# Attention scores in 32x64 tiles, two score tiles of a run copied by ScalarE, and the value transfers issued by GpSimd

## What was changed

- Scores: the 64-row product of a half tile of keys becomes two accumulating products of 32 rows (`dims`), each in 32x64 tiles, and the scores of two steps are interleaved over all eight such tiles. `q_set` and `k_set` have a new layout for that, with even query tiles in two partition groups and odd ones in the other two; their transfers are 16 of 64 KB for each head.
- In steps 3 and 5 of each run ScalarE copies the scores from PSUM to SBUF without the bias, and VectorE then takes the maximum of the copy. Tiles 3 and 5 are among those whose bias is the same in a whole row.
- The transpositions take two tiles in one instruction. ScalarE takes both exponentials of a double in its even step, with the evictions of the pieces between them.
- PV runs in two doubles of a run (14 and 18 blocks of keys) instead of three (5, 13 and 14). Pieces write whole banks of `o_ps`, and which piece is in which double moves.
- `v_set` is one buffer for both heads and is laid out by rotation: seven transfers a unit, issued by GpSimd between the residual additions, instead of 32 issued by SyncE. They wait for the last PV of the unit before (step 6).
- `wout_gated` is one buffer instead of two; the steps of the second norm move by one.

```diff
--- before.py
+++ after.py
 SCORE_RING = 4
-EXP_LAG = 1
+SLOTS = 2
 T_LAG = 2
 QUAD = 32
 QUADS = P // QUAD
 KEY_BLOCKS = T // QUAD
 RUN_COLS = QT * QUAD
-
-
-PV_STEPS = {2: (1, 0, 5), 4: (1, 5, 18), 6: (1, 18, 32), 10: (0, 0, 5), 12: (0, 5, 18), 14: (0, 18, 32)}
-
-PIECES = ((0, "v", 0, 0), (0, "v", 1, 0), (0, "q", 0, 1), (2, "y", 0, -1), (2, "y", 1, -1),
-          (8, "q", 1, 1), (8, "k", 0, 1), (8, "k", 1, 1), (10, "y", 2, -1), (10, "y", 3, -1))
-FIRST_PIECES = (("q", 0), ("q", 1), ("k", 0), ("k", 1))
+V_TRANSFERS = 2 * QUADS - 1
+
+
+COPIED = (3,5,)
+
+PV_STEPS = {4: (1, 0, 7), 6: (1, 7, 16), 12: (0, 0, 7), 14: (0, 7, 16)}
+
+PIECES = ((0, "v", 0, 0, 0), (0, "v", 1, 1, 0), (2, "y", 0, 2, -1), (2, "y", 1, 3, -1),
+          (8, "q", 0, 0, 1), (8, "q", 1, 1, 1), (8, "k", 0, 2, 1),
+          (10, "k", 1, 0, 1), (10, "y", 2, 1, -1), (10, "y", 3, 3, -1))
+FIRST_PIECES = (("q", 0, 0), ("q", 1, 1), ("k", 0, 2), ("k", 1, 3))
+
+LAST_PIECES = ((STEPS, "y", 0, 2), (STEPS, "y", 1, 3), (STEPS + 4, "y", 2, 2), (STEPS + 4, "y", 3, 3))
+LAST_PV = STEPS + 2
+def copied_by_act(u, s):
+
+    return s % QT in COPIED
+
...
-        q_set = [sbuf(f"q_set{a}", [P, T]) for a in range(2)]
-        k_set = [sbuf(f"k_set{a}", [P, HALF]) for a in range(2)]
-        v_set = [sbuf(f"v_set{a}", [P, QUADS, QT, DH]) for a in range(2)]
-
-        s_ps = ctx.enter_context(nc.psum_tensor("s_ps", [P, 2, T], F32))
+
+        q_set = [sbuf(f"q_set{a}", [P, 2, HALF]) for a in range(2)]
+        k_set = [sbuf(f"k_set{a}", [P, 2, HALF]) for a in range(2)]
+
+        v_set = sbuf("v_set", [P, QUADS, 2, QT, DH])
+
+        s_ps = ctx.enter_context(nc.psum_tensor("s_ps", [P, SLOTS, T], F32))
...
                 def place_qk(n, a):
-                    rows = slice(DH * a, DH * a + DH)
-                    sync.wait_ge(qk_staged, 4 * n + 4)
-                    sync.sem_inc(sync_passed, 1)
-                    if not (isinstance(n, int) and n == 0):
-                        sync.wait_ge(scored, STEPS * n - (QT if a == 0 else 0))
-                    for half in range(2):
-                        sync.dma_start(q_set[a][DH * half:DH * half + DH, :],
-                                       stage[rows, 0, :]).then_inc(qk_placed[a], 16)
-                    for half in range(2):
-                        sync.dma_start(k_set[a][DH * half:DH * half + DH, :],
-                                       stage[rows, 1, half * HALF:(half + 1) * HALF]).then_inc(qk_placed[a], 16)
-
-                def place_v(n, a):
-                    if a == 0:
-                        sync.wait_ge(v_staged, 2 * n + 2)
-                        sync.sem_inc(sync_passed, 1)
-                    if not (isinstance(n, int) and n == 0):
-                        sync.wait_ge(pv_done, 2 * n - 1 + a)
-                    for quad in range(QUADS):
-                        for block_of_tile in range(QUADS):
-                            sync.dma_start(v_set[a][QUAD * quad:QUAD * quad + QUAD, block_of_tile, :, :],
-                                           v_stage[QUAD * block_of_tile:QUAD * block_of_tile + QUAD, a, :, :]
-                                           ).then_inc(v_placed[a], 16)
+                    for what in range(2):
+                        for side in range(2):
+                            if a == 0:
+
+                                count = 4 * n + (2 if what == 0 else 3 + side)
+                                if what == 1 or side == 0:
+                                    sync.wait_ge(qk_staged, count)
+                                    sync.sem_inc(sync_passed, 1)
+                            if (what, side) == (0, 0) and not (isinstance(n, int) and n == 0):
+
+                                for slot in range(SLOTS):
+                                    sync.wait_ge(scored[slot], 4 * (QT * n - (SLOTS * 2 if a == 0 else 0)))
+                            for quad in (range(2 * side, 2 * side + 2) if what == 0 else range(side, QUADS, 2)):
+                                for dims in range(2):
+                                    rows = slice(DH * a + QUAD * dims, DH * a + QUAD * dims + QUAD)
+                                    own = slice(QUAD * quad, QUAD * quad + QUAD)
+                                    if what == 0:
+                                        tiles = stage[rows, 0, :].rearrange("p (i r k) -> p r i k", r=2, k=P)[:, side]
+                                        sync.dma_start(q_set[a][own, dims, :].rearrange("p (i k) -> p i k", k=P),
+                                                       tiles).then_inc(qk_placed[a], 16)
+                                    else:
+                                        sync.dma_start(k_set[a][own, dims, :],
+                                                       stage[rows, 1, side * HALF:(side + 1) * HALF]
+                                                       ).then_inc(qk_placed[a], 16)
...
+                def place_v(n):
+                    pool.wait_ge(v_staged, 2 * n + 2)
+                    pool.sem_inc(pool_passed, 1)
+                    if not (isinstance(n, int) and n == 0):
+                        pool.wait_ge(pv_done, 8 * 2 * n)
+                    for turn in range(QUADS):
+                        edge = QUAD * turn
+                        nc.gpsimd.dma_start(v_set[edge:P, turn, :, :, :],
+                                       v_stage[0:P - edge, :, :, :]).then_inc(v_placed, 16)
+                        if turn > 0:
+                            nc.gpsimd.dma_start(v_set[0:edge, turn, :, :, :],
+                                           v_stage[P - edge:P, :, :, :]).then_inc(v_placed, 16)
...
                         residual(n - 1, 0)
+                    if n > 0:
                         residual(n - 1, 1)
+                    place_v(n)
...
-                    evict(k, what, i, 0, regions[k % 2], 0)
+                    if s < STEPS and copied_by_act(u, s + 1):
+                        g = STEPS * u + s + 1
+                        r = (s + 1) % SCORE_RING
+                        act.wait_ge(scored[(s + 1) % SLOTS], 4 * (QT * u + s // 2) + 4)
+                        if live(u, s + 1 - SCORE_RING):
+                            act.wait_ge(turned, g - SCORE_RING + 1)
+                        nc.scalar.activation(scores[:, r, :], s_ps[:, (s + 1) % SLOTS, :], ACT.Copy).then_inc(copied, 1)
+
+                    if s < STEPS:
+                        exponential(u, s)
+                    for piece in pieces_at(u, s):
+                        evict(*piece)
+                    if s < STEPS:
+                        exponential(u, s + 1)
...
+                def smallest(u, s):
+                    if copied_by_act(u, s):
+                        r = s % SCORE_RING
+                        dve.wait_ge(copied, copies(u, s))
+                        nc.vector.tensor_reduce(low[:, r:r + 1], scores[:, r, :], axis=AX.X, op=ALU.max,
+                                                negate=True).then_inc(largest, 1)
+                        return
+                    g = STEPS * u + s
+                    a, qt, r = s // QT, s % QT, s % SCORE_RING
+                    if s % QT == 0:
+                        dve.wait_ge(strip_ready[a], u // B + 1)
+                    if live(u, s - SCORE_RING):
+                        dve.wait_ge(turned, g - SCORE_RING + 1)
+                    dve.wait_ge(scored[s % SLOTS], 4 * (QT * u + s // 2) + 4)
+                    dve.sem_inc(dve_passed, 1)
+                    first = min((QT - 1 - qt) * P, CORNER)
+                    nc.vector.tensor_tensor_reduce(
+                        out=scores[:, r, :], in0=s_ps[:, s % SLOTS, :], in1=strip[a][:, first:first + T],
+                        scale=-1.0, scalar=BIG, op0=ALU.add, op1=ALU.min,
+                        accum_out=low[:, r:r + 1]).then_inc(biased, 1)
+
+                def turn(u, i):
+                    if not live(u, i) or i >= STEPS:
+                        return
+
+                    dve.wait_ge(exped, STEPS * u + i + 2)
+                    run = (i % STEPS) // QT
+                    if i % QT == 0 and live(u, i - STEPS):
+                        dve.wait_ge(pv_done, 8 * (2 * (u - 1) + run + 1))
+                    nc.vector.transpose(p_turned[:, run, i % QT:i % QT + 2, :].rearrange("p s k -> p (s k)"),
+                                        scores[:, i % SCORE_RING:i % SCORE_RING + 2, :].rearrange("p s k -> p (s k)")
+                                        ).then_inc(turned, 2)
+
...
-                def score(u, t):
-                    g = STEPS * u + t
-                    a, qt = t // QT, t % QT
-                    if t % QT == 0:
-                        pe.wait_ge(qk_placed[a], 64 * u + 64)
-                    if live(u, t - 2):
-                        pe.wait_ge(biased, g - 1)
-                    for h in range(2):
-                        rows = slice(DH * h, DH * h + DH)
-                        last = nc.tensor.matmul(s_ps[:, t % 2, h * HALF:(h + 1) * HALF],
```

(154 more changed lines are left out.)

139 lines of the change are left out of this document (49 added, 90 removed).

## The program it belongs to

```python
h = layernorm(x) * (1 + ca) + sa
q, k, v = split(h @ w_qkv.T)                          # (b, 16 heads, 1024, 64)
scores = einsum('bhid,bhjd->bhij', q, k) * 64 ** -0.5
rel = arange(t)[None, :] - arange(t)[:, None] + (t - 1)
scores = scores + rel_bias[rel].transpose(2, 0, 1)    # rel_bias has 255 rows, an index beyond them takes the last
attn = softmax(scores, axis=-1)
out = einsum('bhij,bhjd->bhid', attn, v) @ w_out.T
x = x + ga * out
h = layernorm(x) * (1 + cb) + sb
x = x + gb * fp4_ffn(h)                               # gated, 352 hidden channels, blockwise fp4 rounding
```

## Baseline

| | before |
|---|---|
| median time | 1562.62 us (3 runs, 1562.42 to 1562.63) |
| profiled execution, time / span | 1561.68 us / 1559.9 us |
| mean granted TensorE clock of the profiled execution | 0.969 of full speed |
| TensorE matmul busy | 1455.5 us (93%) |
| VectorE busy | 1392.4 us (89%) |
| ScalarE busy | 933.4 us (60%) |
| GpSimd busy | 516.7 us (33%) |
| DMA moved | 148.95 MB, 90237 packets |

### Its profile

One profiled execution on the slowest core, in us unless ns is written; L12 is line 12 of the kernel. 1 busy time (PEld: TensorE's weight loads), 2 busy tenths in 40 slices (PEclk: granted clock), 3 DMA queues, 4 the chain that ended last, 5 costly groups with the idle time before them and its releaser, 6 DMA issues. The chain is left out here.

```text
span 1559.9 us, 52409 instructions
## 1 busy us (share of the span) xinstructions
PE 1455.5 (93%) x20997; PEld 897.5 (58%) x20997; DVE 1392.4 (89%) x1971; ACT 933.4 (60%) x1555; POOL 516.7 (33%) x490
## 2 busy tenths in 40 slices
PE   6799999999999999999999999999999999874677
PEld 3356656566666565665665656666656565552565
DVE  7599999999999999999999999999999999997996
ACT  4466666666666666666666666666666666652342
POOL 4312232223222322123222322232223322456865
PEclk8799999999999999999999999999999999997897
DMA  6444444444444443444444444444444444410000
GB/s 191 110 102 102 109 118 105 100 106 111 104 108 103 104 104 92 94 109 107 101 104 113 116 101 100 106 114 108 100 98 106 100 96 93 99 29 1 7 20 28
DMA packets 90237, 148.95 MB, mean 95 GB/s; under 512 B 22208, under 2 KB 35712, under 8 KB 90192
## 3 DMA queue, kind: packets, MB, share of 16 engines
q1 hardware_dynamic: 88208, 143.43, 39.0%
q0 software_dynamic: 1840, 4.52, 0.9%
q10 hardware_dynamic: 144, 0.39, 0.1%
HBM read 9.85 MB, written 4.19 MB: 9 GB/s over the span
## 5 line engine op out<-in xcount | busy, mean ns | idle before, releaser
L696 ACT ACTIVATE scores<-scores,low 128x1024 f32<-128x1024 f32 x512 | 587.5, 1148 | 301.0 <-DVE low L729 301.0
L729 DVE CUSTOM_DVE_ANT_0 scores<-s_ps,strip 128x1024 f32<-128x1024 f32 x512 | 619.1, 1209 | 131.3 <-PE s_ps L841 118.0
L739 DVE STREAM_TRANSPOSE p_turned<-scores 128x1024 f32<-128x1024 f32 x512 | 634.9, 1240 | 0.0
L841 PE MATMUL s_ps<-k_set,q_set 64*128 64x512 f32 x2048 | 534.3, 629 | 14.2 <-DVE low L729 7.4
L859 PE MATMUL o_ps<-p_turned,v_set 32*64 32x256 f32 x16384 | 517.6, 380 | 11.5 <-ACT y_out L681 11.5
L859 PEld LDWEIGHTS o_ps<-p_turned,v_set 32*64 32x64 f32 x16384 | 372.0, 132 | 214.1 <-issue 110.8
L604 POOL TENSOR_TENSOR y_out<-y_out,row_inv 128x512 f32<-128x512 f32 x128 | 133.1, 1040 | 725.9 <-ACT y_out L681 725.9
L841 PEld LDWEIGHTS s_ps<-k_set,q_set 64*128 64x128 f32 x2048 | 172.6, 188 | 216.2 <-issue 130.9
L607 POOL TENSOR_TENSOR x_sb<-x_sb,y_out 128x512 f32<-128x512 f32 x128 | 164.5, 1285 | 10.1
L819 PEld LDWEIGHTS o_ps<-wout_gated,o_t 128*128 128x128 f32 x1024 | 119.1, 191 | 50.2 <-issue 47.2
L826 PE MATMUL o_ps<-hT,w_pair 128*128 (+1 forms) x512 | 130.0, 397 | 7.6 <-issue 6.0
(11 more groups left out here) (115 smaller groups left out, 715.5 us busy)
## 6 DMA issues: line engine op xcount, KB each, us to landing
v_set<-v_stage SPq DMA_DIRECT2D x1024, 64.0 KB, 2.0
q_set<-stage SPq DMA_DIRECT2D x128, 256.0 KB, 3.7
h_unit<-hT SPq DMA_DIRECT2D x32, 512.0 KB, 3.3
k_set<-stage SPq DMA_DIRECT2D x128, 128.0 KB, 3.7
x_sb<-x_in SPq DMA_DIRECT2D x4, 512.0 KB, 6.9
corner_up<-bias_t SPq DMA_DIRECT2D x1, 2048.0 KB, 10.1
corners<-corner SPq DMA_DIRECT2D x1, 2048.0 KB, 7.5
strip<-corners POOLq DMA_DIRECT2D x16, 128.0 KB, 2.9
```

Of the source, the lines that this page charges most:

```text
L696: nc.scalar.activation(scores[:, r, :], scores[:, r, :], ACT.Exp, scale=-1.0, bias=low[:, r:r + 1], accum_out=row_sum[:, i:i + 1]).then_in ...
L729: nc.vector.tensor_tensor_reduce(out=scores[:, r, :], in0=s_ps[:, s % 2, :], in1=strip[a][:, first:first + T], scale=-1.0, scalar=BIG, op0 ...
L739: nc.vector.transpose(p_turned[:, run, i % QT, :], scores[:, i % SCORE_RING, :]).then_inc(turned, 1)
L841: last = nc.tensor.matmul(s_ps[:, t % 2, h * HALF:(h + 1) * HALF], q_set[a][rows, qt * P:(qt + 1) * P], k_set[a][rows, :], start=True, sto ...
```

## Timing with the edit

Faster: a run takes 1.6% less time than it did.

The changed kernel takes 1536.9 us (median of 4, 1535.5 to 1540.6) against 1562.5 us: a ratio of 0.9842, 95% interval 0.9823 to 0.9862. It is 25.6 us faster, where 57.6 us were forecast.

What follows compares the result with a forecast made beforehand. TensorE was taken as the bound, its unit falling from 42 to 39.8 us; with 0.4 us given back for uneven steps, 1.8 us a unit, 58 us over 32 units, gave 1505 us, range 1455 to 1570 us.

Steps and rivals of the forecast that it cites:

- TensorE is the bound in the kernel before.: Steady state of the kernel before: TensorE busy for 41.79 us of a 42 us unit, VectorE for 38.17 us.
- A unit is 42 us.: One unit, two heads of a pair in 16 steps, was taken as 42 us, over 32 units.
- Scores in the values' tiles save 1 us a unit, the values straight behind them take 7.5 us a run; a unit of TensorE is 39.8 us.: TensorE: scores 0.12 us less for each of eight pairs; pairs 7.5, values 7.5, projection 4.9 us a half unit.
- VectorE saves part of a fixed share and stays just under TensorE at 36.5 us.: One transposition for two tiles saves part of a fixed share of 1.24 us eight times; VectorE estimated at 36.5 us.
- The strongest way to slower is the late values, 3 us a unit.: Undoubled v_set: 15 us of transfers between steps 6 and 12 overrun the window; 43.2 us a unit, about 1600 us; slower 0.16.
- uneven steps: Three pieces and their evictions on ScalarE in steps 8 and 10; should give back 0.4 us of a unit's saving.

## Afterwards

### Why the prediction was right in direction and wrong in size

Mid-kernel is the stretch from 170 to 1221 us, and the length of a unit is the mean of 27 units there.

The main cause of the measured outcome: with the change TensorE can do a unit in 38.8 us instead of 41.59, and the changed kernel let only 1.09 of these 2.8 us through (40.50 us). Two other parts of the change, the transposition of two tiles in one instruction and the values that are sent late, took back 1.7 us a unit. With both undone the kernel took 1490.9 us with units of 38.82 us. What each cost depends on the order in which they are undone. With the values alone sent earlier the units were 39.72 us: 0.78 us for the values, then 0.90 us for the transposition. With the short transpositions alone they were 39.95 us: 0.55 us for these, then 1.13 us for the values.

- **"TensorE is the bound in the kernel before."** Right: in mid-kernel it was busy for 1045.4 of 1051 us.
- **"A unit is 42 us."** Mis-sized. 42 us was the length of the window asked for, not a period. The reciprocals repeat after 41.59 us. The saving was counted from 0.41 us too high, 13 us over 32 units.
- **"Scores in the values' tiles save 1 us a unit, the values straight behind them take 7.5 us a run; a unit of TensorE is 39.8 us."** The mechanism was right and the size cautious. Values take 3.02 + 3.88 = 6.9 us a run, and the unit comes to 38.8 us. The small score tiles are worth 0.75 us of that: with the score tiles of the kernel before put back, the changed kernel has units of mostly 39.55 us with no wait of TensorE, against 38.80 us. The 38.8 us still hold one wait of some 0.6 us for VectorE's second tile of scores. The Trainium skill, page "TensorEngine Tiling (Array Packing)", section "Key Properties", says that changing the tiling mode drains TensorE. The trace agrees: in the changed kernel scores take 1.72 to 1.77 us until values in tiles of the same shape start, and 1.90 to 1.99 us until a projection in 128x128 tiles does, where nothing waits; scores in 64x128 tiles take 1.92 us until the values start.
- **"VectorE saves part of a fixed share and stays just under TensorE at 36.5 us."** This is the step that failed. It took busy time and the duration of one instruction for throughput. The busy time did fall to 37.0 us a unit (958.9 of 1051 us in mid-kernel). But before, a transposition of 1.24 us was followed by the next instruction after 1.17 us: the fixed share was already covered. Two short ones hold the engine for 2.29 us and the long one for 2.22 us, so it saves 0.07 us; and since it frees both tiles at its end, the next sum waits 0.29 us for it and starts 2.60 us after it. The beat, the time from one double to the next, went from 4.64 us (2.32 us a step) to 4.89 us. Eight of them are 39.1 us, above TensorE's own 38.8 us. The 39.72 us that were measured with the values sent earlier are more than either: VectorE waits there twice a unit for scores (31.3 us in mid-kernel), and TensorE once for ScalarE's copy of the product with the values (13.0 us), a wait that is gone where the transpositions are short. With two short transpositions alone the kernel took 1527.5 us. The Trainium skill, page "VectorE: DVE Perf Modes", section "The TRN2 errata — SBUF-src ops pay a fixed extra latency per instruction", says that many small tiles pay the latency of SBUF once each and a large one pays it once. Between independent instructions on tiles of 1024 columns the runs show only the 0.07 us of it. Whether the 0.29 us before a dependent instruction are this latency is not shown.
- **"The strongest way to slower is the late values, 3 us a unit."** Right as a mechanism, in most units, but it was left out of the sum, and it cost 0.78 to 1.13 us. The transfers were put at 15 us for a window of 12 us; TensorE's wait for them was 1.2 us at most. Part of it comes from the queries and keys that the new layout sends into the same window: with the old score tiles, whose transfers are later, fewer and of 0.75 MB a head instead of 1 MB, the wait fell from 13.8 to 0.7 us in mid-kernel. Whether their number, their bytes or their time does it was not separated.
- **Left out: the prologue.** The first unit has no other work to cover its transfers. 16 issues instead of 4 stand ahead of the first scores, and the granted clock is lower (0.57 of full speed from 74 to 82 us). The second unit starts 6.4 us later, of which 6.0 us were gone with the old score tiles and their 4 transfers a head. In that run the first scores came 2.5 us earlier, the low clock (0.57) stood from 66 to 74 us, and three pieces of the next queries and keys took TensorE 2.8 instead of 4.9 us. The two were not separated.

The miss of 32 us is roughly made up so. In the 28 units between the marks on TensorE 31.2 us were saved where 50.4 were forecast: 11.5 us of the difference from the 42 us, 7.7 us from units of 40.48 instead of 40.2 us. The prologue with the first unit cost 6.4 us where 1.8 were to be saved. The last three units and what follows them cost 3.8 us where 5.4 were to be saved; why was not looked into. That is 36.5 us, and 4.5 us less by the medians, since the two profiled executions differ by only 21.1 us. That 40.2 us came so close was luck: TensorE was put 1.0 us too high and the waits 1.3 us too low (1.7 us, against 0.4 us for uneven steps, for which no row was given).

What each part of the change is worth depends on the others. Values in two doubles, put alone into the kernel before, made it slower (1583.4 us): VectorE has no scores for 1.32 us after the long double, and TensorE then waits for VectorE. The copies by ScalarE free the slot of scores earlier: without them TensorE's weights wait 53.3 us for VectorE in mid-kernel instead of 32.0 us, and the changed kernel took 1555.7 us, although VectorE's maximum takes as long (1.22 us) as the sum that it replaces. The small score tiles, the largest edit, cost 29 us in the kernel as it was changed (1507.7 us without them). What they save on TensorE was hidden by VectorE's beat, their transfers delay the prologue and, as far as the waits show, the values, and their interleaving gives VectorE the first tile of a double 0.9 us later; of these only the prologue has a price of its own, 6.0 us.

### What to carry to other kernels

Take the period of a loop from a mark that comes once in it; for what lies outside the loop, take a mark that stands in the same place in both kernels. Compare engines by their beat (start to start, with the idle time behind their own results) and not by busy time or by the duration of one instruction. When a change makes the bounding engine quicker by several per cent, and the next engine is 9% below it, ask first whether the same change lengthens that engine's beat. Merging two instructions saves little where they already overlapped (0.07 us of 2.29 us here), and it frees buffers later (0.29 us of waiting).

### What the runs showed of the hardware

- Queries in pieces of 512 bytes cost the queue little more for a byte than long ones. In all, q1 took 25.9% of the span for 93.08 MB in the changed kernel and 21.3% for 76.26 MB with the old layout, 0.278 and 0.279% for each MB. The packets of the queries alone, with the others of these sizes taken off, took 43 ns for 512 bytes and 322 ns for 4096 bytes, 7% more for a byte. What the small transfers cost in the prologue was issue time: 0.63 to 0.78 us each on SyncE (5.00 to 6.20 us for 8), about what one of 256 KB takes (0.57 us and more), and there are four times as many. The Trainium skill, page "DMA: Bandwidth & Descriptors", section "Why small descriptors are slow (HBM only)", says that transfers within SBUF are spared the penalty of small pieces; the numbers agree but for these 7%.
- GpSimd issued a transfer every 0.5 us (0.49 to 0.62 us each), and 7 more issues a unit did not delay the kernel: the one that had them was 20 us faster.
